# Graph layer and mixture of experts: nodes' first edges by search instead of histogram, target scores carried inside the edge sum

**Profile.** How to read it: one execution, slowest core, us unless ns; L and a number is a source line. 1 busy time by engine, 2 the same in 40 slices (tenths; PEclk the granted TensorE clock), 3 DMA queues, 4 the chain that set the end, 5 groups by cost and what they waited for, 6 DMA issues and landing times. The chain is left out here.

```text
span 2242.3 us, 40416 instructions
## 1 busy us (share of the span) xinstructions
PE 1542.3 (69%) x9088; PEld 1147.7 (51%) x9089; DVE 1399.3 (62%) x3376; ACT 1039.5 (46%) x3557; POOL 1208.8 (54%) x1167
## 2 busy tenths in 40 slices
PE   4794002666666666666566566466799999999994
PEld 3683001344443443444344333124688888888884
DVE  4595053666766677667676666956566666666663
ACT  2300004577677676786646557442233333333331
POOL 1003737777777777777777772400344454445442
PEclk9855555777776777778777778685899999999997
DMA  6201035556555565554444341238323222223235
GB/s 204 98 0 33 2 125 148 147 156 176 154 166 165 151 171 161 160 167 112 111 110 113 109 110 33 99 131 261 94 51 49 47 47 47 47 47 48 48 48 139
DMA packets 142956, 240.14 MB, mean 107 GB/s; under 512 B 33595, under 2 KB 104327, under 8 KB 140262
## 3 DMA queue, kind: packets, MB, share of 16 engines
q0 software_dynamic: 63648, 141.85, 26.9%
q1 hardware_dynamic: 79206, 97.37, 13.1%
HBM read 182.74 MB, written 62.78 MB: 109 GB/s over the span
## 5 line engine op out<-in xcount | busy, mean ns | idle before, releaser
L785 POOL DMA_INDIRECT z<-zt,srcV x832 | 795.1, 956 | 287.4 <-issue 183.8
L1051 PE MATMUL ups<-z,hot 128*128 128x260 f32 x1664 | 619.0, 522 | 210.7 <-ACT z L803 150.9
L803 ACT ACTIVATE z<-z 128x64 f32<-128x64 f32 x2496 | 606.6, 333 | 5.2 <-ACT z L815 4.8
L1051 PEld LDWEIGHTS ups<-z,hot 128*128 128x128 f32 x1664 | 387.2, 255 | 407.2 <-DVE acc L966 228.6
L966 DVE TENSOR_TENSOR acc<-ups,acc 128x260 f32 x832 | 349.2, 420 | 227.9 <-PE ups L1051 207.7
L1577 POOL DMA_INDIRECT x2d<-y,dest x112 | 192.5, 1718 | 298.9 <-ACT y L1677 281.8
L1612 PE MATMUL hps<-exT,w 128*128 128x256 f16 x2736 | 309.9, 274 | 6.8 <-issue 5.6
L1623 PE MATMUL yps<-w,hparts 128*128 x2688 | 302.6, 273 | 0.0
L1612 PEld LDWEIGHTS hps<-exT,w 128*128 x2736 | 267.0, 98 | 43.0 <-issue 11.0
L1623 PEld LDWEIGHTS yps<-w,hparts 128*128 128x128 f16 x2688 | 263.0, 98 | 29.8
L1665 ACT ACTIVATE h<-hps,b1T 128x256 f32<-128x256 f32 x456 | 185.4, 473 | 61.1 <-PE hps L1612 45.2
(11 more groups left out here) (311 smaller groups left out, 1551.3 us busy)
## 6 DMA issues: line engine op xcount, KB each, us to landing
wraw<-in_L_ffn_W_dram SPq DMA_DIRECT2D x64, 256.0 KB
wsplit<-wparts SPq DMA_DIRECT2D x64, 256.0 KB, 3.1
w<-wsplit SPq DMA_DIRECT2D x16, 1024.0 KB, 23.7
z<-zt,srcV POOLq DMA_INDIRECT x832
x2d<-x SPq DMA_DIRECT2D x7, 896.0 KB, 6.3
xnd<-xnorm SPq DMA_DIRECT2D x7, 896.0 KB, 4.8
out_dram<-x2d SPq DMA_DIRECT2D x5, 1250.0 KB, 13.1
x<-in_x_dram SPq DMA_DIRECT2D x6, 896.0 KB, 10.1
```

The lines of the kernel that those rows point to most:

```text
L785: pool.indirect_dma_start(out=z[:, g % 2, j, :], out_offset=None, in_=zt[:, :], in_offset=bass.IndirectOffsetOnAxis(ap=K["srcV"][:, n:n + ...
L803: ins = act.activation(part, part, ACT.Copy, scale=z[:, h, j, D + hd:D + hd + 1])
L1051: pe.matmul(ups[j % NB][:, 0:ZW], hot[:, (j // HB) % 2, j % HB, :], z[:, h, j, :], start=True, stop=True).then_inc(multiplied, 1)
```

**Timings so far.**

| what | value |
|---|---|
| median of three runs | 2246.5 us (2244.66 to 2248.64) |
| the profiled execution's own time | 2243.99 us |
| its span | 2242.3 us |
| busy: PE, DVE, ACT, POOL | 69%, 62%, 46%, 54% of the span |
| feature gathers of the edge sum (L785) | 832, 795.1 us busy on POOL, 287.4 us idle before them |

**Computes.**

```python
z  = einsum('nd,hdf->nhf', layernorm(x), W)            # 4 heads of 64
es = einsum('nhf,hf->nh', z, att[:, :64]);  ed = einsum('nhf,hf->nh', z, att[:, 64:])
e  = leaky_relu(es[src] + ed[dst], 0.01);   e = where(e == 0, -1000, e)
ex = exp(e - segment_max(e, dst)[dst])
x  = x + segment_sum(ex / segment_sum(ex, dst)[dst] * z[src], dst)
x  = x + top2_of_8_experts(layernorm(x))               # 256 -> 1024 -> gelu -> 256
```

**Modification.** The histogram goes. The edge numbers lie in DRAM as 784 tiles in 112 runs of 7. For each node the kernel finds in three steps how many edges have a smaller target: comparisons of all node numbers with the first target of each run, multiplied on TensorE by the differences of the runs' tile heads, give the 7 heads of the node's run; comparing with those gives its tile; the tile's 128 targets are fetched by an indirect DMA for each window of nodes, and counted. The search stands in the block of the projection, and the plan and the scatter of target scores in that block too. The edge numbers stay integers in DRAM and are cast after the fetch. The carry of target scores over edges moves into the block of the edge sum, in the memory of `acc`, of which the lower part is cleared behind it. VectorE's order in the projection is unrolled and changed. ScalarE copies the target scores in an instruction of their own.

```diff
-def project_nodes(nc, K, x, W, att, src, dst, zt, ed_visit):
...
+def nodes_and_plan(nc, K, x, W, att, src, dst, zt, ed_visit, ids, flags_tab, marks_tab, wtab):
...
+    RUNS = 112
+    RT = ETILES // RUNS
+    RE = RT * P
...
-            with dve.Fori(0, EC // (2 * HG)) as i:
-                for s in range(2):
-                    at = (2 * i + s) * HG
-                    dve.wait_ge(used, 2 * i + s + 1)
-                    for k, (to, width) in enumerate(((hiHot, NT), (loHot, P))):
-                        dve.tensor_tensor(to[:, s, :, :], number[:, 0:width, :],
-                                          partB[:, k, bass.ds(at, HG)].unsqueeze(1).to_broadcast([P, width, HG]),
-                                          ALU.is_equal).then_inc(hot, 1)
...
-            by_node(dve.tensor_copy(count[:, :], hist[:, 0:NT]))
...
+            dve.wait_ge(edges_in[1], 48)
+            by_look(dve.tensor_copy(heads[:, :], dstI[:, :].rearrange("r (t e) -> r t e", e=P)[:, :, 0]))
...
+            by_look(dve.scalar_tensor_tensor(out=bound[:, :], in0=heads[:, 0:1], scalar=1.0, in1=later[:, :], op0=ALU.add, op1=ALU.mult))
...
+            dve.tensor_scalar(over[0:RUNS, :], numberI[0:RUNS, :], bound[:, 0:1], None, ALU.is_gt).then_inc(look, s.one())
...
+            by_look(dve.tensor_tensor(steps_up[:, 0:RT], heads[:, :], sps[0][0:RUNS, 0:RT], ALU.subtract))
...
+            def find_tiles():
+                dve.wait_ge(made, 2)
+                by_look(dve.tensor_copy(nodeF[:, :], nodeI[:, :]))
+                dve.wait_ge(runs_found, 1)
+                found = sps[1][:, 0:NT * (RT + 1)].rearrange("p (w k) -> p w k", k=RT + 1)
+                by_look(dve.tensor_tensor(lessT[:, :, :], found[:, :, 0:RT], nodeF[:, :].unsqueeze(2).to_broadcast([P, NT, RT]), ALU.is_lt))
+                by_look(dve.tensor_reduce(tile_of[:, :], lessT[:, :, :], AX.X, ALU.add))
+                by_look(dve.scalar_tensor_tensor(out=tile_of[:, :], in0=found[:, :, RT], scalar=float(RT), in1=tile_of[:, :],
+                                                 op0=ALU.mult, op1=ALU.add))
+                by_look(dve.tensor_scalar(tile_of[:, :], tile_of[:, :], -1.0, 0.0, ALU.add, ALU.max))
+                by_look(dve.tensor_scalar(tile_ix[:, :], tile_of[:, :], float(ETILES), None, ALU.add))
+                K["tiles_at"] = s.n
...
+            def count_edges(c):
+                at = slice(c * C, (c + 1) * C)
+                dve.wait_ge(rows_in[c], 16 * C)
+                by_look(dve.tensor_tensor(less[:, at, :], rowsI[:, at, :], nodeF[:, at].unsqueeze(2).to_broadcast([P, C, P]), ALU.is_lt))
+                by_look(dve.tensor_reduce(at_node[:, at], less[:, at, :], AX.X, ALU.add))
+            for c in range(3):
+                statistics(c)
+            moments(0)
+            normalize(0)
+            find_tiles()
+            statistics(3)
+            statistics(4)
+            normalize(1)
+            statistics(5)
+            statistics(6)
+            moments(1)
+            normalize(2)
+            count_edges(0)
+            normalize(3)
+            count_edges(1)
+            normalize(4)
+            count_edges(2)
+            count_edges(3)
+            normalize(5)
+            count_edges(4)
+            normalize(6)
+            count_edges(5)
+            count_edges(6)
+            by_look(dve.scalar_tensor_tensor(out=at_node[:, :], in0=tile_of[:, :], scalar=float(P), in1=at_node[:, :],
+                                             op0=ALU.mult, op1=ALU.add))
+            dve.tensor_copy(at_later[:, 0:NT - 1], at_node[:, 1:NT]).then_inc(look, s.one())
+            by_look(dve.memset(at_later[:, NT - 1:NT], float(EDGES)))
+            K["found_at"] = s.n
+            dve.wait_ge(spread, 1)
+            dve.tensor_copy(start[:, 0:NT], sps[2][:, 0:NT]).then_inc(look, s.one())
+            by_look(dve.memset(start[:, NT:NT + 1], float(EDGES)))
...
+            dve.tensor_tensor(empty[:, :], at_node[:, :], sps[3][:, 0:NT], ALU.is_equal).then_inc(look, s.one())
...
+            by_flag(dve.tensor_copy(d, vrI[:, 1, :, :]))
+            dve.wait_ge(fetched[0], 16 * VB)
...
+            pool.wait_ge(ids_out, 32)
+            pool.wait_ge(look, K["tiles_at"])
+            for w in range(NT):
+                pool.indirect_dma_start(
+                    out=rowsI[:, w, :], out_offset=None, in_=ids.rearrange("k (t e) -> (k t) e", e=P),
+                    in_offset=bass.IndirectOffsetOnAxis(ap=tile_ix[:, w:w + 1], axis=0)).then_inc(rows_in[w // C], 16)
             pool.wait_ge(planned, 1)
...
                 for b in range(VB):
                     pool.indirect_dma_start(
-                        out=vr[:, k, b, :], out_offset=None, in_=ids.rearrange("k (t e) -> (k t) e", e=P),
+                        out=vrI[:, k, b, :], out_offset=None, in_=ids.rearrange("k (t e) -> (k t) e", e=P),
                         in_offset=bass.IndirectOffsetOnAxis(ap=tile[:, k, b:b + 1], axis=0)).then_inc(fetched[k], 16)
...
-            pool.wait_ge(node, K["placed_at"])
+            pool.wait_ge(look, K["placed_at"])
+            pool.wait_ge(cleared, 16)
+            pool.wait_ge(z_out, NT + 2)
             for w in range(NT):
                 pool.indirect_dma_start(
                     out=ed_visit[:, :], out_offset=bass.IndirectOffsetOnAxis(ap=at_nodeI[:, w:w + 1], axis=0),
-                    in_=K["att_node"][:, w, HEADS:2 * HEADS], in_offset=None).then_inc(placed, 16)
...
+            pe.wait_ge(filled, 5)
+            pe.wait_ge(look, K["heads_at"])
+            pe.matmul(sps[0][0:RUNS, 0:RT], below[0:RUNS, 0:RUNS], heads[:, :], start=True, stop=True).then_inc(shifted, 1)
+            pe.wait_ge(look, K["steps_at"])
+            for w in range(NT):
+                mm = pe.matmul(sps[1][:, w * (RT + 1):(w + 1) * (RT + 1)], over[0:RUNS, w * P:(w + 1) * P], steps_up[:, :], start=True, stop=True)
+            mm.then_inc(runs_found, 1)
...
+            pe.matmul(sps[3][:, 0:NT], above[:, :], at_node[:, :], start=True, stop=False)
+            pe.matmul(sps[3][:, 0:NT], corner[:, :], at_later[:, :], start=False, stop=True)
+            pe.matmul(sps[2][:, 0:NT], from_first[:, :], at_node[:, :], start=True, stop=True).then_inc(spread, 1)
...
-def aggregate(nc, K, zt, flags_tab, marks_tab, ed_tab, W1, W2, wsplit):
+def aggregate(nc, K, zt, ed_visit, flags_tab, marks_tab, ed_tab, W1, W2, wsplit):
...
+        flat = acc[:, :, :].rearrange("p w z -> p (w z)")
+        ed_first = flat[:, 0:VE * HEADS].rearrange("p (e h) -> p e h", h=HEADS)
+        ed_all = flat[:, VE * HEADS:2 * VE * HEADS].rearrange("p (h e) -> p h e", h=HEADS)
+        rows = flat[0:HEADS, 2 * VE * HEADS:2 * VE * HEADS + 2 * P].rearrange("h (k p) -> h k p", k=2)
+        carried = flat[0:HEADS, 2 * VE * HEADS + 2 * P:2 * VE * HEADS + 3 * P + 1]
+        OVER = -(-(2 * VE * HEADS + 3 * P + 1) // ZW)
...
-            dve.memset(acc[:, :, :], 0.0).then_inc(set_up, 1)
-            dve.wait_ge(set_up, 8)
+            dve.memset(acc[:, OVER:NT, :], 0.0).then_inc(set_up, 1)
+            n = Tally()
+            for h in range(HEADS):
+                dve.tensor_tensor(ends[:, 1, h:h + 1], K["whole_row"][:, :], K["joined"][:, 0:1], ALU.mult).then_inc(math, n.one())
+            dve.memset(carried, 0.0).then_inc(math, n.one())
+            dve.wait_ge(ed_in, 16)
+            for h in range(HEADS):
+                dve.tensor_tensor_scan(ed_all[:, h, :], K["goes_on"][:, :], ed_first[:, :, h], 0.0, ALU.mult, ALU.add).then_inc(math, n.one())
+            dve.wait_ge(math, n.n)
...
+            for h in range(HEADS):
+                dve.tensor_tensor_scan(ed_all[:, h, :], K["goes_on"][:, :], ed_first[:, :, h], first_ed[:, h:h + 1],
+                                       ALU.mult, ALU.add).then_inc(math, n.one())
+            K["ed_at"] = n.n
+            dve.wait_ge(ed_out, 16 * HEADS)
+            dve.memset(acc[:, 0:OVER, :], 0.0).then_inc(set_up, 1)
+            dve.wait_ge(set_up, 9)
...
+            sp.sem_inc(parts_free, 2)
+            load(0, 0)
+            load(0, 1)
+            sp.wait_ge(K["placed"], 16 * NT)
+            sp.dma_start(ed_first, ed_visit[0:P * VE, :].rearrange("(p t) h -> p t h", p=P)).then_inc(ed_in, 16)
+            sp.wait_ge(math, K["ed_at"])
+            for h in range(HEADS):
+                sp.dma_start(ed_tab[h, :, :].rearrange("(p b) e -> p (b e)", b=VB), ed_all[:, h, :]).then_inc(ed_out, 16)
+            sp.wait_ge(ed_out, 16 * HEADS)
+            tables(0, 0)
+            tables(1, 1)
...
-            pe.wait_ge(set_up, 8)
+            pe.wait_ge(math, K["ends_at"])
+            pe.transpose(ups[0][0:HEADS, 0:P], ends[:, 0, :], K["ident"][:, :])
+            pe.transpose(ups[1][0:HEADS, 0:P], ends[:, 1, :], K["ident"][:, :]).then_inc(turned, 1)
+            pe.wait_ge(math, K["carried_at"])
+            pe.transpose(ups[2][:, 0:HEADS], carried[:, 0:P], K["ident"][0:HEADS, 0:HEADS]).then_inc(turned, 1)
+            pe.wait_ge(set_up, 9)
```

(245 more changed lines are left out.)

556 lines of the change are left out of this document (179 added, 377 removed).

**Estimate beforehand.** It took a serial chain ahead of the edge sum, which then issues gathers at about the scatters' pace, as the bound. First feature gather 112 us earlier, 3 us charged: 2246.5 - 112 + 3 = 2137.5 us, range 2122 to 2155.

**After the run.** Change in run time: -4.5%.

| | before | changed |
|---|---|---|
| median | 2246.8 us | 2146.1 us (2143.2 to 2149.0, four runs) |
| ratio | | 0.9551, 95% interval 0.954 to 0.9563 |
| span of the profiled execution | 2242.3 us | 2141.5 us |
| first feature gather of the edge sum | 312.3 us | 204.0 us |
| first score copy (VectorE's first work on gathered features) | 354.1 us | 252.2 us |

The kernel is 100.7 us faster. The first feature gather comes 108.3 us earlier, the last one 102.5 us, and the end moves by about as much as the last. So the whole gain arises ahead of the edge sum, and some 6 us of it are lost between the first gather and the last.

The account below looks back on a forecast made before the run.

Parts of the forecast that it names:

- The ground, a serial chain whose shift reaches the end unchanged: Ahead of the edge sum almost everything is serial, so a shift of the edge sum's start reaches the end unchanged.
- The row gathers start near 38 us and end near 101: Beside the projection: 49 gathers of tile rows, 63 us by the scatters' pace, replace the 85 us histogram.
- the strongest way to a slower kernel: Each row gather waits for the previous landing, 3.8 us instead of 1.3; time about 2262 us; slower given 0.03.
- Plan near 113, fetches to 133, scatters to 196: After the search: plan (8.7 us) ends near 113, 14 fetches (19.5 us) near 133, 49 scatters near 196.
- Leaving two blocks takes some 4 us, the first gather comes near 200: After the scatters: leaving two blocks puts the first feature gather near 200 instead of 312.3, 112 us earlier.
- Carry and first 32 gathers are about level, 3 us for their meeting: Edge sum's start: 33 us carry plus table loads and part clearing beside 42 us of gathers; 3 us charged.

**Why the prediction was right, and where its sizes were off.**

The main cause is measured. Before, a histogram of the target nodes held TensorE and VectorE for 85 us between the projection and everything that GpSimd does. Now a search with 49 indirect gathers of edge tiles stands in its place, and these gathers run on GpSimd while the projection runs on the other engines. With them held back until the projection had ended the kernel took 2205.1 us, against 2146.1: the place beside the projection is worth 59 us, more than half of the 101.

The rest is read from the timelines. GpSimd's first fetch of edge numbers for the visits, which waits for the histogram or the search and for the plan, came at 196.7 us before, comes at 172.2 with the search held back, and at 111.8 in the changed kernel. So it moved by 24.5 us through the search in itself and by 60.4 through its place. From the last scatter to the first feature gather, where the carry of target scores lay, 10.6 us are left of 34.1, a gain of 23.6. From the first feature gather to the last the edge sum takes 5.8 us more, since the scans of the carry now slow gathers, and fetches with scatters take 0.2 more. That is 60.4 + 24.5 + 23.6 - 5.8 - 0.2 = 102.5 us, by which the last gather comes earlier; the time fell by 100.7. The moved carry thus brings some 18 us. With the feature gathers held until the carry was stored the kernel took 2172.6 us, 26.5 more, but there the carry waits for the end of the block first, and the first feature gather comes 45.4 us after the last scatter, not 34.1 as in the kernel before.

Point by point:

- **The ground, a serial chain whose shift reaches the end unchanged**, held. With 48 of 49 scatters left out, in one run, the first feature gather moved by 60.6 us and the time by 60.7. In the change the first gather moved by 108.3 us, the last by 102.5 and the time by 100.7; the first two differ by what the gathers lose on the way, which the last point explains. Two readings were about 1 us off: the last scatter ended at 278.2 us and not at 279, and the first feature gather came 34.1 us behind it and not 33.
- **The row gathers start near 38 us and end near 101** was right in the number: 36.9 and 99.6. The start was luck in part. It was taken from the first normalization of the kernel before; in truth the gathers wait for the search's first matmuls, small ones that take 21 us of TensorE ahead of the projection and that the sum gave no term. That each gather might wait for its landing, the strongest way to a slower kernel, did not happen: they come 1.26 us apart, and not 3.8, which fits that pace and the 2.5 us that a fetch of before took from issue to landing.
- **Plan near 113, fetches to 133, scatters to 196** was a little long: fetches from 111.8, scatters from 129.3 to 193.5. The pace of the fetches was taken from a stretch in which three of them had taken 1.3 to 1.7 us instead of 0.95, beside comparisons and scalings on VectorE; now these fall beside three scatters, which take 1.5 to 1.8 us.
- **Leaving two blocks takes some 4 us, the first gather comes near 200** was the step that failed most, and the 4 us had no row behind them. Leaving took 10.6 us, and the gather came at 204.0. GpSimd's drain at the end of the block ended 9.2 us after its last scatter's record. The kernel before has a drain there too, 5.2 us beyond the last scatter, hidden behind the carry; taking the carry out of the block laid it bare. It stands in the trace of before among the instructions of the block's end, not among the busy ones. That trace would have given 5.2 of the 9.2 us; where the other 4 come from stays open.
- **Carry and first 32 gathers are about level, 3 us for their meeting** was right in kind and too small. The carry's side ended with the clearing of the sums at 248.8 us, the gathers' side gave VectorE's first work on gathered features at 252.2. But the cost was not in who came last: eight gathers beside the scans lost 6.4 us, and gathers pace the edge sum to its end. With one operand of the scans in PSUM none was slow and the time was 2137.3 us; with the scans cut the same way but both operands in SBUF it was 2144.8.

So 3.7 us for the later first gather (108.3 us earlier and not 112) and 3.4 us for the slowed gathers (6.4 and not 3) make 7.1 of the 8.6 us by which 2137.5 was too low; the rest is less than the spread of the runs.

**What to carry to other kernels.**

Ask which engine's queue is the path before a long stage: here it was GpSimd's chain of indirect DMAs, and 49 gathers moved onto it ahead of that chain did not lengthen the projection beside which they ran. When work is taken out of a block, look at which engine's drain would then end last in that block, for what was hidden behind the moved work comes to light. When an indirect gather and VectorE run side by side, count VectorE's instructions with two operands in SBUF, look in the trace for others beside which a gather is longer than usual, and reckon with the loss at the end of the gathers' queue and not only at the first wait.

**What the runs showed of the hardware.**

- A scan with two SBUF operands delays an indirect gather whose record starts within it (one that started only 0.05 us after the beginning of a scan was not held). Beside scans of 1.94 us the gathers took 1.61 to 2.35 us instead of 0.95, beside scans cut into halves of 1.05 us up to 1.78, and beside such halves with one operand in PSUM 0.95. The Trainium skill, page SBUF — State Buffer, says in its section Who interferes with whom that a VectorE instruction with two SBUF inputs contends with a GpSimd instruction that reads SBUF; the traces agree. That the gather's read of its indices is what waits was not tried by itself.
- It is not a matter of scans. In the kernel before, a comparison of two 32-bit operands in SBUF (`flags<-vr`) held a fetch that started within it; so did a scaling of 3584 bf16 elements with one operand in SBUF (`flags<-flags`), in 1.09 us. The held fetch ends 0.8 us after VectorE's instruction:

```profile
209.30 1.08 DVE L508 TENSOR_TENSOR flags<-vr 128x896 bf16<-128x896 f32 x1
209.51 1.69 POOL L590 DMA_INDIRECT vr<-ids,tile  x1 [0.30 <-issue]
...
212.66 1.09 DVE L525 TENSOR_SCALAR flags<-flags 128x3584 bf16<-128x3584 bf16 x1
213.12 1.44 POOL L590 DMA_INDIRECT vr<-ids,tile  x1 [0.30 <-issue]
```

- A clearing of `acc` of 6.56 us (128 x 7800) from 242.2 us on, with no SBUF input, left the gathers beside it at 0.95 us.
- GpSimd's drain at the end of a block ended 5.2 us after the last indirect DMA's record with 63 of them in the block, 5.3 with 64, 9.2 with 112 (in six kernels), and 5.8 and 6.2 with 832. Its length is not explained.
